# A four-layer kernel on eight cores: a bank of its own for the last attention unit, a reordered projection, a later table load, biases as matrix rows, and no filler matmuls in two layers

## The chip, the cores and the metric

One Trainium2 chip runs the same program on its 8 cores; each core has one image of 16x16 positions and 192 channels. The engines named here are PE (TensorE: matmuls and their weight loads, shown as PE and PEld), DVE (VectorE), ACT (ScalarE), POOL (GpSimd) and SP, whose queue issues most of the transfers. PE writes only to the banks of the PSUM memory (eight, called bank 0 to 7), and ACT and DVE read them. The metric is the device time of the slowest core in microseconds (us); less is better.

## What is computed

Four layers follow each other, and only the input and the result leave the chip.

```python
x = _L0_conv_ref(x, ...)   # windowed attention with relative positions, then an MLP
x = _L1_conv_ref(x, ...)   # layernorm, 192 -> 12 -> 192 with a swish gate, residual
x = _L2_conv_ref(x, ...)   # 2-D FFT, two block-diagonal complex layers, softshrink, inverse FFT, residual
x = _L3_conv_ref(x, ...)   # as L0, with weights of its own
# L2, per frequency and block:
o1 = relu(compl_mul_add(sub, w1) + b1)
o2 = softshrink(compl_mul_add(o1, w2) + b2, 0.01)
```

## The kernel before

Every engine has a list of instructions written out by hand; the lists are tied together by semaphores only, so an instruction that waits holds up all that stands behind it on its engine. The tokens are two tiles (t = 0, 1) of 128, and channels go in two halves (c = 0, 1) of 96.

**Attention (L0 and L3).** `front_pe` and `front_act` make queries, keys and values. In L0, `front_act` loads ACT's table for Exp right behind the normalised input (line 912) and then copies the queries `qT` out of PSUM; PE's relative-position products (L475) wait for `qT`. The scores are worked off in 16 units (two for each of 8 pairs): PE makes scores (L541, L558), DVE finds the maximum (L780), ACT takes exponentials (L952), PE transposes the result into a bank `PT[u]` (L578), and DVE or ACT copies it out (`save_pt`, L376). `PT` alternates between banks 4 and 6, so `transposes` waits until unit u - 2 has been copied. After the last unit, 15, come the corner outputs (L633), the turned inverse sums (L594), outputs (L619, L604), and the projection (L642): four products, `projection(t, n)` for token tile t and output group n, in the order (0,0), (1,0), (0,1), (1,1). DVE multiplies the second output group by the inverse sums in two halves (L838), and `projection(0, 1)` needs the first. Then DVE adds the residual and makes the second layernorm's statistics. `border_values_act` (L943) on ACT waits for POOL to fill padded values (L397), which waits for the transfer of a bias vector to all partitions (`along`).

**L1** (`bottleneck`). Two transposes for each token tile, PE's product with 12 columns (L1029), a gate on ACT and DVE (L1046, L1055), PE's transform of the hidden values (L1035), a copy on DVE (L1057), and the part added to the spectrum (L1063). **L2** (`fourier`). For each half c: ACT copies the spectrum (L1149), PE multiplies with the first layer's weights (`mix`, L1096 to L1099), ACT adds the bias and takes Relu in two passes, real and imaginary (L1153), PE multiplies with the second layer's weights, ACT adds the second bias in two passes (L1159), DVE clips (L1167) and subtracts (L1170), PE transposes (L1134), DVE copies (L1173), and PE makes the inverse transform (L1141). `add_to_image` (L1068), two products, puts L1's own output into the same banks.

**Fillers.** `keep_warm(n, bank)` (L191) issues n matmuls of 128x128 zeros that nobody reads. There are two such calls in `bottleneck`'s `pe_part` and two in `fourier`'s, 2, 2, 3 and 2 matmuls; each is two instructions in the trace. Others stand at the start, in each attention layer behind the first transposes and around the second layernorm, and ahead of L3; those remain.

Of the kernel before, what the change touches and what calls it, by code (L numbers as in the profile page):

```python
# [14 lines left out]
ALU = mybir.AluOpType  # L15
# [55 lines left out]
for _name, _n in (("ident", 128), ("vectors", 2 * len(VECTORS)), ("q_masks", 4), ("rel_masks", 2), ("L0_k_b", 2), ("L3_k_b", 2), ("L0_b1", FT), ("L3_b1", FT),   # L71
                  ("L2_biases", 8)):
    START[_name] = (sum(n for _, n in START.values()), _n)
# [38 lines left out]
def build(nc, a, out):  # L112
    with ExitStack() as ctx:
# [167 lines left out]
        def attention_block(L, first, stored):  # L281
# [72 lines left out]
            PT = [ps[0:HALF, (4, 6)[u % 2], :] for u in range(UNITS)]  # L354
# [207 lines left out]
            def transposes(pe, u):  # L562
                if u in BORDERS:
                    for done in border_ready:
                        pe.wait_ge(done, BORDERS.index(u) + 1)
                else:
                    pe.wait_ge(exp_done, u + 1)
                if u == 1:

                    pe.wait_ge(q_ready, max(Q_ORDER.index((0, slot)) for slot in range(3)) + 1)  # L570
                if u >= 2:
                    pe.wait_ge(pt_saved[by_vector(u - 2)], saves(u - 2, by_vector(u - 2)))
                is_full = UNIT_ORDER[u][0] == "full"
# [75 lines left out]
            def attention_pe(pe):  # L649
# [254 lines left out]
            def front_act(act):  # L904
# [90 lines left out]
        def bottleneck():  # L995
# [22 lines left out]
            def pe_part(pe, spectrum_of_x, dft):  # L1018
# [5 lines left out]
                keep_warm(2, G_BANK)  # L1024
# [7 lines left out]
                keep_warm(2, G_BANK)  # L1032
# [41 lines left out]
        def fourier(x_ready, add_to_spectrum, add_to_image):  # L1074
# [4 lines left out]
            fw = sb("L2_weights", [CH, 2, 2, 3, CH])  # L1079
            fb = constants("L2_biases", CH).rearrange("p (n c t) -> p n c t", n=2, c=2)  # L1080
            spec, spec1, spec2, clip = [sb(n, [CH, 2, 2 * MODES]) for n in ("spectrum", "mixed_1", "mixed_2", "clipped")]
            specT = sb("spectrum_T", [MH, 3, C])
            loaded, negated = sem("L2_loaded"), sem("L2_negated")
# [5 lines left out]
            m2, r2 = sem("L2_layer2"), sem("L2_layer2_saved")  # L1089
# [25 lines left out]
            def pe_part(pe):  # L1115
                pe.wait_ge(negated, 1)
                for c in range(2):
                    add_to_spectrum(pe, c, ps[0:CH, F_BANKS[c], 0:2 * MODES]).then_inc(f_mm, 1)
                for c in range(2):
                    pe.wait_ge(f_ev, c + 1)  # L1120
                    mix(ps[0:CH, M1_BANKS[c], 0:2 * MODES], 0, c, spec[:, c, :]).then_inc(m1, 1)
                for c in range(2):
                    pe.wait_ge(r1, 2 * c + 2)
# [13 lines left out]
                keep_warm(2, IDLE_BANK)  # L1137
# [7 lines left out]
            def act_part(act):  # L1145
                act.wait_ge(loaded, 16 * len(loads))
                for c in range(2):
                    act.wait_ge(f_mm, c + 1)
                    nc.scalar.copy(spec[:, c, :], ps[0:CH, F_BANKS[c], 0:2 * MODES]).then_inc(f_ev, 1)  # L1149
# [36 lines left out]
            return dict(negate_pool=negate_pool, pe=pe_part, spectrum_of_x=spectrum_of_x, dft=dft, act=act_part, dve=dve_part,  # L1186
# [10 lines left out]
        with nc.Block() as block:  # L1197
# [35 lines left out]
            def _(pool):  # L1233
# [9 lines left out]
                pool.wait_ge(ones_by_pool_set, 2)  # L1243
                A0["N1"].wait_normalised(pool, TILES - 1)
# [81 lines left out]
def layout(inputs):  # L1326
# [37 lines left out]
    blocks = np.zeros((4, BS, 2, 2, 2, 4, BS), np.float32)  # L1364
    for n in range(2):
# [3 lines left out]
    shared["L2_weights"] = blocks.reshape(CH, 4, 2 * CH)  # L1369
    a["L2_biases"] = np.stack([a[f"L2_conv_b{n}"].reshape(2, CH, 2) for n in (1, 2)]).transpose(2, 0, 1, 3)  # L1370
# [22 lines left out]
```

## Time and profile before

| | |
|---|---|
| median of the runs | 122.88 us (lowest 122.87) |
| profiled execution, its own time | 123.14 us |
| its span (slowest core, core 2) | 121.3 us; all cores 120.3 to 121.3 |
| busy on core 2 | PE 111.9 us (92%), PEld 90.5 (75%), ACT 74.8 (62%), DVE 64.8 (53%), POOL 38.5 (32%) |
| chain that ended last | PE 57%, ACT 12%, DVE 10%, DMA 7%, SP's queue 6% of the span |
| granted TensorE clock | 1.00 in every stretch of core 2 |

The span is the time between the first and the last instruction of a core; 1.84 us of the execution's own time lie outside it. A busy PE is not a PE at its peak: each matmul's record contains the time to its last result, while the next one streams already. A granted clock of 1.00 stands for 2.4 GHz, 0.50 for 1.2 GHz.

### The profile page before, as it was taken

What the parts mean: (1) busy time and instruction counts of PE and PEld (TensorE: products, weight loads), DVE (VectorE), ACT (ScalarE), POOL (GpSimd) and SP (SyncE); (2) the same over time, 40 slices, a digit from 0 to 9 for tenths busy, and PEclk for the clock granted to TensorE, in tenths of its full rate; (3) what the DMA queues carried; (4) which work ended last, traced back from release to release, by engine and by line L of the source; (5) the groups of instructions that cost most, each with busy time, mean ns of one, the idle gap of its engine ahead of it and who ended that gap; (6) DMA issues with size and microseconds to landing.
All of it is one profiled execution on the core that took longest, in us unless ns stands there. A gap on an engine that the chain in (4) does not pass through costs nothing.

```text
span 121.3 us, 3376 instructions; the slowest of 8 cores (120.3 to 121.3 us)
## 1 busy us (share of the span) xinstructions
PE 111.9 (92%) x1310; PEld 90.5 (75%) x1310; DVE 64.8 (53%) x181; ACT 74.8 (62%) x235; POOL 38.5 (32%) x103
## 2 busy tenths in 40 slices
PE   6988999689999989999899988999999999989991
PEld 6987987466677869985567978889666676868980
DVE  5843377768783760055303473437778976491011
ACT  4258386999895374362546027829999976547330
POOL 8599804107231079016700002570104351000000
DMA  4529349800059900229500000000000000000002
GB/s 100 114 38 178 90 80 216 190 6 0 5 92 247 198 30 24 39 33 280 151 0 0 5 0 0 0 0 5 3 0 5 0 5 0 8 0 0 0 0 65
DMA packets 6677, 6.70 MB, mean 55 GB/s; under 512 B 707, under 2 KB 5956, under 8 KB 6662
## 3 DMA queue, kind: packets, MB, share of 16 engines
q1 hardware_dynamic: 6470, 6.37, 24.0%
q8 instruction: 10, 0.16, 0.6%
q10 hardware_dynamic: 192, 0.12, 0.4%
q14 instruction: 5, 0.04, 0.1%
HBM read 6.29 MB, written 0.20 MB: 53 GB/s over the span
## 4 chain that ended last, share of the span: by engine, by line
PE 57%; ACT 12%; DVE 10%; DMA 7%; SPq 6%; issue 4%; POOL 1%; ACTq 0%; POOLq 0%
PE ps L710 9%; PE ps L578 7%; DMA vectors_along_channels<-in_along 7%; SPq L196 6%; PE ps L703 6%; ACT probs L952 5%; PE ps L541 5%; PE ps L604 4%; PE ps L512 3%; PE ps L558 2%; DVE L_ln_stats L222 2%; PE ps L642 2%; ACT xnT L265 2%; DVE x_n L248 2%; PE ps L1096 2%
## 5 line engine op out<-in xcount | busy, mean ns | idle before, releaser
L952 ACT ACTIVATE probs<-ps,neg_max 112x196 f32<-112x196 f32 (+1 forms) x64 | 26.6, 453 | 0.5 <-DVE neg_max L780 0.5
L780 DVE TENSOR_REDUCE neg_max<-ps 112x2 f32<-112x392 f32 (+1 forms) x32 | 16.7, 560 | 4.8 <-PE ps L541 3.3
L578 PE MATMUL ps<-constants_and_vectors,probs 112*98 112x112 f32 (+1 forms) x128 | 16.9, 268 | 1.2 <-ACT probsT L376 1.1
L578 PEld LDWEIGHTS ps<-constants_and_vectors,probs 112*98 112x98 f32 (+1 forms) x128 | 12.1, 127 | 5.8 <-issue 4.2
L952 ACT ACTIVATION_READ_ACCUMULATOR probs<-ps,neg_max 112x1 f32 (+1 forms) x64 | 15.1, 236 | 0.0
L191 PE MATMUL ps<-idle_operand 128*128 128x128 f32 x90 | 13.9, 304 | 1.0 <-DVE idle_operand L1301 1.0
L191 PEld LDWEIGHTS ps<-idle_operand 128*128 128x128 f32 x90 | 12.8, 217 | 1.0 <-DVE idle_operand L1301 1.0
L201 ACT ACT_TABLE_LOAD x9 | 11.5, 1283 | 1.3 <-PEq L1384 1.2
L710 PE MATMUL ps<-xnT,L_w 96*128 96x256 f32 x48 | 11.9, 383 | 0.2
L376 DVE COPY probsT<-ps 98x448 f32<-98x448 f32 (+1 forms) x16 | 10.0, 633 | 2.0 <-PE ps L578 2.0
L541 PE MATMUL ps<-k_pair,q_pair 64*112 64x196 f32 x96 | 10.5, 345 | 0.0
L897 DVE TENSOR_TENSOR x_res<-x_res,ps 128x192 f32<-128x192 f32 x4 | 1.4, 355 | 17.0 <-PE ps L703 17.0
L974 ACT ACTIVATE hT<-ps,constants_and_vectors 128x256 f32<-128x256 f32 x12 | 5.6, 470 | 7.5 <-PE ps L710 7.5
L710 PEld LDWEIGHTS ps<-xnT,L_w 96*128 96x128 f32 x48 | 8.8, 190 | 1.4 <-ACT xnT L265 0.6
L376 ACT COPY probsT<-ps 98x448 f32<-98x448 f32 (+1 forms) x16 | 8.8, 559 | 1.4 <-PE ps L578 1.3
L703 PE MATMUL ps<-L_w,hT 128*128 128x192 f32 x48 | 9.5, 330 | 0.0
L265 ACT ACTIVATE xnT<-ps,constants_and_vectors 96x128 f32<-96x128 f32 x10 | 4.5, 454 | 7.7 <-PE ps L258 7.7
L541 PEld LDWEIGHTS ps<-k_pair,q_pair 64*112 64x112 f32 x96 | 7.4, 172 | 2.4 <-issue 1.5
L785 POOL TENSOR_SCALAR probs<-probs,border_inv 128x196 f32<-128x196 f32 x8 | 7.2, 902 | 6.3 <-DVE border_inv L790 6.0
L703 PEld LDWEIGHTS ps<-L_w,hT 128*128 128x128 f32 x48 | 8.2, 190 | 0.8 <-ACT hT L974 0.4
L229 ACT ACTIVATE L_ln_std<-L_ln_moments,epsilon 128x1 f32<-128x1 f32 x8 | 2.2, 292 | 9.8 <-DVE L_ln_moments L224 9.8
L388 POOL COPY k_pair<-constants_and_vectors 32x1176 f32<-32x1176 f32 (+1 forms) x8 | 7.3, 914 | 2.3 <-DVE x_n L248 1.9
(121 smaller groups left out, 190.3 us busy)
## 6 DMA issues: line engine op xcount, KB each, us to landing
L_w<-in_L_conv_mlp_w SPq DMA_DIRECT2D x4, 576.0 KB, 8.0
k_pair<-in_key_onehot SPq DMA_DIRECT2D x6, 98.0 KB, 3.0
L_w_qkv<-in_L_qkv SPq DMA_DIRECT2D x2, 192.0 KB
L_w_proj<-in_L_proj SPq DMA_DIRECT2D x2, 192.0 KB, 5.7
L_rel_pos<-in_L_rel_pos SPq DMA_DIRECT2D x15, 24.5 KB, 2.1
L_w_qkv<-in_L_qkv SPq DMA_DIRECT2D x2, 144.0 KB, 3.4
vectors_along_channels<-in_along SPq DMA_DIRECT2D x1, 288.0 KB, 4.5
dft<-in_dft SPq DMA_DIRECT2D x1, 288.0 KB, 5.4
```

The lines of the kernel that those rows point to most:

```text
L191: nc.tensor.matmul(ps[:, bank, 0:128], idle[:, :], idle[:, :], start=True, stop=True)
L196: queue.dma_start(dst, src).then_inc(done, 16)
L201: nc.scalar.activation(unused[:, n:n + 1], epsilon[:, 0:1], function)
L376: copy(probsT[:, u, 0:cols], PT[u][:, 0:cols]).then_inc(pt_saved[by_vector(u)], 1)
L388: nc.gpsimd.tensor_copy(k_pair[rows, slots, 1:WINDOWS, :].rearrange("c s w k -> c s (w k)"), k_bias[rows, 0:n].rearrange("c (s o) -> c s o ...
L541: mm = nc.tensor.matmul(S[bank][0:QHALF, t, :], q_pair[rows, par, slot, QHALF * t:QHALF * t + QHALF], k_pair[rows, slot, 0, :], start=True ...
L578: mm = nc.tensor.transpose(PT[u][:, at:at + q], probs[0:q, u % RING, t, HALF * k:HALF * k + HALF], start[0:q, 0:q])
L703: return nc.tensor.matmul(ps[:, Y_BANKS[t], 0:C], hT[:, f, 128 * t:128 * t + 128], w2[:, f, :], start=f == 0, stop=f == FT - 1)
L710: mm = nc.tensor.matmul(ps[:, H_BANKS[f % 3], 0:TOK], w1[:, k, 128 * f:128 * f + 128], xnT[0:CH, k, :], start=k == 0, stop=k == 1)
L780: nc.vector.tensor_reduce(neg_max[0:rows, u % RING, :], S[s_bank(u)][0:rows, :, :], AXX, ALU.max, negate=True).then_inc(max_done, 1)
L785: op(probs[:, u % RING, t, :], probs[:, u % RING, t, :], border_inv[:, u % RING, t:t + 1], None, ALU.mult).then_inc(border_ready[t], 1)
L952: ex = nc.scalar.activation(probs[0:rows, u % RING, t, :], S[s_bank(u)][0:rows, t, :], ACT.Exp, bias=neg_max[0:rows, u % RING, t:t + 1], a ...
```

## The change

Six things are different.

1. `PT` of the last unit lies in bank 2, and its transposes no longer wait for unit 13's copy.
2. The projection's order is (0,0), (0,1), (1,0), (1,1).
3. In L0 the Exp table is loaded behind the first four masked queries instead of ahead of the copies of `qT`.
4. L2's biases are a 97th row of its weights, met by a row of ones and zeros in `spectrum` and `mixed_1`, which POOL writes once in L0 (four small memsets). ACT's Relu is one pass for each half without a bias; the second layer has no ACT pass, and DVE clips and subtracts straight from PSUM. The row of weights is one more transfer of 3 KB, and the constants' transfer is 8 columns narrower.
5. `add_to_image` stands between the two groups of transposes instead of ahead of them.
6. The four `keep_warm` calls of L1 and L2 are gone.

```diff
-            PT = [ps[0:HALF, (4, 6)[u % 2], :] for u in range(UNITS)]
+            PT = [ps[0:HALF, (4, 6)[u % 2] if u < UNITS - 1 else 2, :] for u in range(UNITS)]
...
-                if u >= 2:
+                if 2 <= u < UNITS - 1:
                     pe.wait_ge(pt_saved[by_vector(u - 2)], saves(u - 2, by_vector(u - 2)))
...
                 projection(pe, 0, 0)
-                pe.wait_ge(corner_saved, 1)
-                projection(pe, 1, 0)
 
             def mlp_pe(pe):
                 pe.wait_ge(o_saved, OUTS)
                 projection(pe, 0, 1).then_inc(proj_done, 1)
+                pe.wait_ge(corner_saved, 1)
+                projection(pe, 1, 0)
...
                 if first:
                     N1.save_act(act, [1])
-                    load_table(ACT.Exp, 1)
...
                 for n in range(1, len(Q_ORDER) - 2):
                     masked_act(act, n)
+                if first:
+                    load_table(ACT.Exp, 1)
                 act.wait_ge(v_product, 1)
...
                 N.transposes_pe(pe, 1)
-                keep_warm(2, G_BANK)
                 N.wait_saved(pe)
...
                 mm.then_inc(h_product, 1)
-                keep_warm(2, G_BANK)
                 pe.wait_ge(gated, 1)
...
-            fw = sb("L2_weights", [CH, 2, 2, 3, CH])
+            fw = sb("L2_weights", [CH + 1, 2, 2, 3, CH])
...
-                     (fw[:, :, :, 0:2, :].rearrange("p n c t o -> p (n c) (t o)"), a["L2_weights"])]
+                     (fw[0:CH, :, :, 0:2, :].rearrange("p n c t o -> p (n c) (t o)"), a["L2_weights"][0:CH]),
+                     (fw[CH:CH + 1, :, :, 0:2, :].rearrange("p n c t o -> p (n c) (t o)"), a["L2_weights"][CH:CH + 1])]
...
+            def bias_rows_pool(pool):
+
+                for n, tile in enumerate((spec, spec1)):
+                    for part in range(2):
+                        if n or part:
+                            pool.wait_ge(rows_set, 2 * n + part)
+                        nc.gpsimd.memset(tile[CH:CH + 1, :, part * MODES:(part + 1) * MODES], 1.0 - part
+                                         ).then_inc(rows_set, 1)
...
-                    if c == 0:
-                        pe.wait_ge(f_ev, 2)
+                    if c == 1:
                         for t in range(TILES):
                             add_to_image(pe, t, ps[:, Y_BANKS[t], 0:C])
-                    else:
-                        keep_warm(3, IDLE_BANK)
                     pe.wait_ge(shr, c + 1)
...
                     mm.then_inc(tr, 1)
-                keep_warm(2, IDLE_BANK)
                 pe.wait_ge(sT, 2)
...
-                    for t in range(2):
-                        nc.scalar.activation(spec1[:, c, t * MODES:(t + 1) * MODES],
-                                             ps[0:CH, M1_BANKS[c], t * MODES:(t + 1) * MODES], ACT.Relu,
-                                             bias=fb[:, 0, c, t:t + 1]).then_inc(r1, 1)
-                for c in range(2):
-                    act.wait_ge(m2, c + 1)
-                    for t in range(2):
-                        nc.scalar.activation(spec2[:, c, t * MODES:(t + 1) * MODES],
-                                             ps[0:CH, M2_BANKS[c], t * MODES:(t + 1) * MODES], ACT.Identity,
-                                             bias=fb[:, 1, c, t:t + 1]).then_inc(r2, 1)
+                    nc.scalar.activation(spec1[0:CH, c, :], ps[0:CH, M1_BANKS[c], 0:2 * MODES], ACT.Relu).then_inc(r1, 1)
...
-                    dve.wait_ge(r2, 2 * c + 2)
-                    nc.vector.tensor_scalar(clip[:, c, :], spec2[:, c, :], -SHRINK, SHRINK, ALU.max, ALU.min
+                    dve.wait_ge(m2, c + 1)
+                    nc.vector.tensor_scalar(clip[:, c, :], ps[0:CH, M2_BANKS[c], 0:2 * MODES], -SHRINK, SHRINK, ALU.max, ALU.min
                                             ).then_inc(cl, 1)
                     dve.wait_ge(cl, c + 1)
-                    nc.vector.tensor_tensor(spec2[:, c, :], spec2[:, c, :], clip[:, c, :], ALU.subtract).then_inc(shr, 1)
+                    nc.vector.tensor_tensor(spec2[:, c, :], ps[0:CH, M2_BANKS[c], 0:2 * MODES], clip[:, c, :], ALU.subtract).then_inc(shr, 1)
...
                 pool.wait_ge(ones_by_pool_set, 2)
+                pool.wait_ge(rel_zeroed[0], 1)
+                pool.wait_ge(A0["rel_pos_zeroed"], 2)
+                F["bias_rows_pool"](pool)
+                pool.wait_ge(F["rows_set"], 4)
                 A0["N1"].wait_normalised(pool, TILES - 1)
```

What the change moves on PE at the end of L0's attention is shown by these rows of its list (minus: before, plus: now; the names are destination, operands, and in brackets the semaphores waited for). First the transposes of units 14 and 15 and the corner outputs behind them:

```order
 L578 MATMUL ps<-constants_and_vectors,probs 98x112 [waits L0_pt_saved_dve,L0_exp_done]
 L578 MATMUL ps<-constants_and_vectors,probs 98x112 x3
-L578 MATMUL ps<-constants_and_vectors,probs 98x112 [waits L0_pt_saved_act,L0_exp_done]
+L578 MATMUL ps<-constants_and_vectors,probs 98x112 [waits L0_exp_done]
 L578 MATMUL ps<-constants_and_vectors,probs 98x112 x3
 L633 MATMUL ps<-probsT,v_win 32x4 [waits L0_pt_saved_dve,L0_pt_saved_act]
```

Unit 15's first transpose has lost its wait for ACT's copy; the corner outputs keep theirs. A little further on PE, the four projections, with the fillers that stay behind them:

```order
 L642 MATMUL ps<-L_w_proj,oT 128x192 [waits L0_outputs_saved,L0_projection_loaded]
+L642 MATMUL ps<-L_w_proj,oT 128x192 [waits L0_outputs_saved]
 L642 MATMUL ps<-L_w_proj,oT 128x192 [waits L0_corner_outputs_saved]
-L642 MATMUL ps<-L_w_proj,oT 128x192 [waits L0_outputs_saved]
 L642 MATMUL ps<-L_w_proj,oT 128x192 [waits L0_corner_outputs_saved,L0_outputs_saved]
 L191 MATMUL ps<-idle_operand 128x128 x7
```

The product that finishes tile 0 has moved from third to second place. In L2, PE's list from the end of the second layer's products (L1097, L1099) to the inverse transform (line numbers of the change differ: its L1141 is the transposes, L1067 `add_to_image`, L1147 the inverse transform):

```order
 L1097 MATMUL ps<-mixed,L_weights 96x144
 L1099 MATMUL ps<-mixed,L_weights 96x144
-L1068 MATMUL ps<-L_weights,L_hid_T 128x192 x2
-L1134 MATMUL ps<-constants_and_vectors,mixed 96x96 x3
-L191 MATMUL ps<-idle_operand 128x128 x3
-L1134 MATMUL ps<-constants_and_vectors,mixed 96x96 x3
-L191 MATMUL ps<-idle_operand 128x128 x2
-L1141 MATMUL ps<-spectrum_T,idft 128x192 x6
+L1141 MATMUL ps<-constants_and_vectors,mixed 96x96 x3
+L1067 MATMUL ps<-L_weights,L_hid_T 128x192 x2
+L1141 MATMUL ps<-constants_and_vectors,mixed 96x96 x3
+L1147 MATMUL ps<-spectrum_T,idft 128x192 x6
```

`add_to_image` has moved behind the first transposes, into the place of three fillers, and the two fillers ahead of the inverse transform are gone.

## Rows read from the trace of the kernel before

**Rows 1.** Timeline, core 2, L0: start us, duration us, instruction, [idle before <-releaser].
```profile
19.99 1.20 POOL L397 COPY v_win<-vectors_along_channels 98x192 f32<-98x192 f32 x4 [5.03 <-DMA vectors_along_channels<-in_along]
...
21.28 0.98 ACT L943 COPY v_win<-ps 28x192 f32<-28x192 f32 x3 [1.01 <-POOL v_win L397]
```
**Rows 2.** Timeline, core 5, the same instruction on ACT.
```profile
20.71 0.96 ACT L943 COPY v_win<-ps 28x192 f32<-28x192 f32 x3
```
**Rows 3.** Timeline, core 2: second tile's queries and relative positions, L0, then L3.
```profile
8.21 1.41 PEld L459 LDWEIGHTS ps<-xnT,L_w_qkv 97*128 97x128 f32 x12 [0.31 <-ACT xnT L265]
...
10.30 1.56 PEld L475 LDWEIGHTS ps<-L_rel_pos,qT 128*32 128x32 f32 x64 [0.68 <-DMA L_rel_pos<-in_L_rel_pos]
...
74.97 1.41 PEld L459 LDWEIGHTS ps<-xnT,L_w_qkv 97*128 97x128 f32 x12 [0.31 <-ACT xnT L265]
...
76.66 1.56 PEld L475 LDWEIGHTS ps<-L_rel_pos,qT 128*32 128x32 f32 x64 [0.27 <-issue]
```
**Rows 4.** Timeline, core 2: a one-row memset, and POOL's first padded keys.
```profile
1.10 0.27 DVE L1303 MEMSET xnT<- 1x256 f32 x1
...
5.71 3.84 POOL L388 COPY k_pair<-constants_and_vectors 32x1176 f32<-32x1176 f32 x4 [1.43 <-DVE x_n L248]
```
**Rows 5.** Timeline, core 2: the last unit's end in L0; last row L3.
```profile
35.69 0.23 ACT L952 ACTIVATION_READ_ACCUMULATOR probs<-ps,neg_max 112x1 f32 x1
...
35.84 1.06 ACT L376 COPY probsT<-ps 98x512 f32<-98x512 f32 x2
...
36.54 0.37 PEld L578 LDWEIGHTS ps<-constants_and_vectors,probs 112*98 112x98 f32 x4 [0.44 <-issue]
...
101.71 0.37 PEld L578 LDWEIGHTS ps<-constants_and_vectors,probs 112*98 112x98 f32 x4 [0.43 <-issue]
```
**Rows 6.** Tile `oT`, core 2, 36 to 41 us: duration ns min/median/max, first and last start.
```profile
L642 PE MATMUL ps<-L_w_proj,oT x8: 326/326/430, 39.1 to 40.4; 128*128 128x192 f32 x8
...
L838 DVE TENSOR_TENSOR oT<-ps,inverse_image x2: 280/286/291, 39.2 to 39.5; 128x128 f32<-128x128 f32 x2
```
**Rows 7.** Chain that ended last, core 2, L2: start us, duration us, what.
```profile
64.89 0.49 PE ps L1096 x2
...
65.87 0.84 PE ps L1068 x4
...
67.79 0.26 PE ps L1134 x3
```
**Rows 8.** Groups by form, 55 to 75 us: busy us, mean ns | idle before.
```profile
L1159 ACT ACTIVATE mixed<-ps,constants_and_vectors 96x144 f32<-96x144 f32 x4 | 1.3, 372 | 0.7 <-PE ps L1099 0.7
...
L1170 DVE TENSOR_TENSOR mixed<-mixed,clipped 96x288 f32<-96x288 f32 x2 | 0.9, 454 | 0.1
L1173 DVE COPY spectrum_T<-ps 96x288 f32<-96x288 f32 x2 | 0.9, 450 | 0.3 <-PE ps L1134 0.3
...
L1167 DVE TENSOR_SCALAR clipped<-mixed 96x288 f32<-96x288 f32 x2 | 0.6, 306 | 5.1 <-ACT mixed L1159 5.1
```
**Rows 9.** Timeline, core 2: what L1's transform (L1035) waits for.
```profile
58.49 0.18 DVE L1055 TENSOR_TENSOR L_hid<-ps,L_gate 128x24 f32<-128x24 f32 x1 [1.41 <-ACT L_gate L1046]
```
**Rows 10.** Chain that ended last, core 2, L1.
```profile
58.23 0.54 PE ps L191 x4
58.77 1.11 PE ps L1035 x4
...
60.50 0.71 PE ps L1063 x2
```
**Rows 11.** PE by stretch: us, busy (x), clock, DMA, GB/s; core 2, then core 1's end.
```profile
56.40:58.70 2.30, 1.23 (x8) 1.00 1.05 262
...
120.00:120.50 0.50, 0.00 (x0) 0.51 0.00 0
```
**Rows 12.** Line L191's matmuls at the start (core 1) and at 40 us (core 2).
```profile
L191 PE MATMUL ps<-idle_operand x13: 371/421/579, 1.0 to 3.8; 128*128 128x128 f32 x13
...
L191 PE MATMUL ps<-idle_operand x14: 273/276/276, 40.5 to 42.0; 128*128 128x128 f32 x14
```

More of the change, by code:

```diff
@@ L71 @@
 for _name, _n in (("ident", 128), ("vectors", 2 * len(VECTORS)), ("q_masks", 4), ("rel_masks", 2), ("L0_k_b", 2), ("L3_k_b", 2), ("L0_b1", FT), ("L3_b1", FT),
-                  ("L2_biases", 8)):
+                  ):
     START[_name] = (sum(n for _, n in START.values()), _n)
@@ L1077, in fourier @@
             idft = sb("idft", [MH, 3, TOK])
-            fw = sb("L2_weights", [CH, 2, 2, 3, CH])
-            fb = constants("L2_biases", CH).rearrange("p (n c t) -> p n c t", n=2, c=2)
-            spec, spec1, spec2, clip = [sb(n, [CH, 2, 2 * MODES]) for n in ("spectrum", "mixed_1", "mixed_2", "clipped")]
+            fw = sb("L2_weights", [CH + 1, 2, 2, 3, CH])
+            spec, spec1 = sb("spectrum", [CH + 1, 2, 2 * MODES]), sb("mixed_1", [CH + 1, 2, 2 * MODES])
+            spec2, clip = sb("mixed_2", [CH, 2, 2 * MODES]), sb("clipped", [CH, 2, 2 * MODES])
             specT = sb("spectrum_T", [MH, 3, C])
-            loaded, negated = sem("L2_loaded"), sem("L2_negated")
+            loaded, negated, rows_set = sem("L2_loaded"), sem("L2_negated"), sem("L2_bias_rows_set")
             loads = [(dft[:, :, :], a["dft"].rearrange("(t p) m -> p t m", p=128)),
                      (idft[:, :, :], a["idft"].rearrange("(k p) t -> p k t", p=MH)),
-                     (fw[:, :, :, 0:2, :].rearrange("p n c t o -> p (n c) (t o)"), a["L2_weights"])]
+                     (fw[0:CH, :, :, 0:2, :].rearrange("p n c t o -> p (n c) (t o)"), a["L2_weights"][0:CH]),
+                     (fw[CH:CH + 1, :, :, 0:2, :].rearrange("p n c t o -> p (n c) (t o)"), a["L2_weights"][CH:CH + 1])]
             f_mm, f_ev = sem("L2_spectrum"), sem("L2_spectrum_saved")
             m1, r1 = sem("L2_layer1"), sem("L2_layer1_saved")
-            m2, r2 = sem("L2_layer2"), sem("L2_layer2_saved")
+            m2 = sem("L2_layer2")
             cl, shr = sem("L2_clipped"), sem("L2_shrunk")
@@ L1118, in pe_part @@
                     add_to_spectrum(pe, c, ps[0:CH, F_BANKS[c], 0:2 * MODES]).then_inc(f_mm, 1)
+                pe.wait_ge(rows_set, 4)
                 for c in range(2):
@@ L1122, in pe_part @@
                 for c in range(2):
-                    pe.wait_ge(r1, 2 * c + 2)
+                    pe.wait_ge(r1, c + 1)
                     mix(ps[0:CH, M2_BANKS[c], 0:2 * MODES], 1, c, spec1[:, c, :]).then_inc(m2, 1)
                 for c in range(2):
-                    if c == 0:
-                        pe.wait_ge(f_ev, 2)
+                    if c == 1:
                         for t in range(TILES):
                             add_to_image(pe, t, ps[:, Y_BANKS[t], 0:C])
-                    else:
-                        keep_warm(3, IDLE_BANK)
                     pe.wait_ge(shr, c + 1)
@@ L1148, in act_part @@
                     act.wait_ge(f_mm, c + 1)
-                    nc.scalar.copy(spec[:, c, :], ps[0:CH, F_BANKS[c], 0:2 * MODES]).then_inc(f_ev, 1)
+                    nc.scalar.copy(spec[0:CH, c, :], ps[0:CH, F_BANKS[c], 0:2 * MODES]).then_inc(f_ev, 1)
                 for c in range(2):
                     act.wait_ge(m1, c + 1)
-                    for t in range(2):
-                        nc.scalar.activation(spec1[:, c, t * MODES:(t + 1) * MODES],
-                                             ps[0:CH, M1_BANKS[c], t * MODES:(t + 1) * MODES], ACT.Relu,
-                                             bias=fb[:, 0, c, t:t + 1]).then_inc(r1, 1)
-                for c in range(2):
-                    act.wait_ge(m2, c + 1)
-                    for t in range(2):
-                        nc.scalar.activation(spec2[:, c, t * MODES:(t + 1) * MODES],
-                                             ps[0:CH, M2_BANKS[c], t * MODES:(t + 1) * MODES], ACT.Identity,
-                                             bias=fb[:, 1, c, t:t + 1]).then_inc(r2, 1)
+                    nc.scalar.activation(spec1[0:CH, c, :], ps[0:CH, M1_BANKS[c], 0:2 * MODES], ACT.Relu).then_inc(r1, 1)
             def dve_part(dve, next_norm):
                 for c in range(2):
-                    dve.wait_ge(r2, 2 * c + 2)
-                    nc.vector.tensor_scalar(clip[:, c, :], spec2[:, c, :], -SHRINK, SHRINK, ALU.max, ALU.min
+                    dve.wait_ge(m2, c + 1)
+                    nc.vector.tensor_scalar(clip[:, c, :], ps[0:CH, M2_BANKS[c], 0:2 * MODES], -SHRINK, SHRINK, ALU.max, ALU.min
                                             ).then_inc(cl, 1)
                     dve.wait_ge(cl, c + 1)
-                    nc.vector.tensor_tensor(spec2[:, c, :], spec2[:, c, :], clip[:, c, :], ALU.subtract).then_inc(shr, 1)
+                    nc.vector.tensor_tensor(spec2[:, c, :], ps[0:CH, M2_BANKS[c], 0:2 * MODES], clip[:, c, :], ALU.subtract).then_inc(shr, 1)
                 for c in range(2):
@@ L1184, in dve_part @@
                         next_norm.normalise_dve(dve, 0)
-            return dict(negate_pool=negate_pool, pe=pe_part, spectrum_of_x=spectrum_of_x, dft=dft, act=act_part, dve=dve_part,
+            return dict(negate_pool=negate_pool, bias_rows_pool=bias_rows_pool, rows_set=rows_set, pe=pe_part, spectrum_of_x=spectrum_of_x, dft=dft, act=act_part, dve=dve_part,
                         weights=(loads, loaded), y_added=y_added)
@@ L1364, in layout @@
     blocks = np.zeros((4, BS, 2, 2, 2, 4, BS), np.float32)
+    biases = np.stack([a[f"L2_conv_b{n}"].reshape(2, CH, 2) for n in (1, 2)]).transpose(0, 1, 3, 2)
     for n in range(2):
@@ L1368, in layout @@
             blocks[b, :, n, :, :, b, :] = w[:, b].transpose(1, 0, 3, 2)
-    shared["L2_weights"] = blocks.reshape(CH, 4, 2 * CH)
-    a["L2_biases"] = np.stack([a[f"L2_conv_b{n}"].reshape(2, CH, 2) for n in (1, 2)]).transpose(2, 0, 1, 3)
+    shared["L2_weights"] = np.concatenate([blocks.reshape(CH, 4, 2 * CH), biases.reshape(1, 4, 2 * CH)])
     a["vectors"] = np.concatenate([pairs(columns[n]) for n in VECTORS], 1)
```

## The prediction

> **What bounds the kernel now.** I read the granted clock first, then the chain that ended last, then the timeline of the places that the diff touches, and last the groups by form. The clock is 1.00 in every stretch of the slowest core, so all durations below are at 2.4 GHz unless I say otherwise. The chain belongs to PE for 57% of the span; the rest is handovers, in which PE waits for ACT, DVE or a transfer. A gain is to be had only in such a handover, and a loss only in one or in PE's speed. The profiled execution took 123.14 us, 0.26 more than the median of 122.88; I sum changes and take them from the median. All rows are of core 2, the slowest, unless another is named.
>
> **Exp table later (change 3).** From the second tile's keys and queries to the first relative positions (L459 to L475) L0 takes 10.30 - 8.21 = 2.09 us, and L3, which has no table load there, 76.66 - 74.97 = 1.69 [rows 3]. So up to 0.40 us of PE's start can move forward. But later in L0 on core 2, ACT stands 1.01 us behind POOL's padded values, and POOL stands 5.03 us behind the transfer of a bias vector [rows 1]. A transfer does not come earlier because PE does. What starts 0.40 us earlier waits 0.40 us longer there. On core 5 the same instruction waits for nothing [rows 2], so other cores may keep the gain; the time is the slowest core's. I take 0, with 0 to 0.40 as bounds.
>
> **Memsets and the extra transfer (change 4, set-up).** The nearest row for a memset of one row is DVE's 0.27 us [rows 4]; four on POOL are about 1.1 us. They stand ahead of the padded keys, where POOL idles 1.43 us [rows 4], so they cost nothing. Without that cover, 1.1 us on POOL would push the padded keys, which PE's scores read. The transfer of 3 KB is for weights that L2 reads after 60 us; one more issue on its queue is hidden. Bounds 0 and a loss of 0.3, where the memsets take longer than the gap.
>
> **Last unit (change 1).** PE idles 0.44 us in L0 and 0.43 in L3 before unit 15's transposes [rows 5]. The exponentials they read end at 35.69 + 0.23 = 35.92, ahead of that idle time (from 36.10 to 36.54), so the only thing left there is the wait for unit 13's copy, which started at 35.84 and whose first part takes half of 1.06. The bank removes that wait. The corner outputs still need the same copy, and it is over by 36.4, when the moved transposes (0.37) end near 36.5. I take 0.40 in each layer, 0.80 together (bounds 0.60, where the corner outputs catch part of it, and 0.87).
>
> **Projection order (change 2).** DVE's addition for the first tile follows `projection(0, 1)`, the third product before and the second now. PE's L642 shows eight passes, two for each product, with starts from 39.1 to 40.4 [rows 6]: the sixth pass, which ends the third product, is over near 40.4, and now it is the fourth. What the second product needs is `oT`'s first half, saved when the first L838 ends, 39.25 + 0.29 = 39.54 [rows 6]; the first product (two passes from 39.12) covers most of the time until then. With a handover of 0.3 (I take less than the 0.44 of rows 5, since weights can be ready) and a pass of 0.33 [rows 6], it ends near 40.2. That is 0.2 in each layer, 0.4 together, bounds 0 and 0.4 in each: nothing, if the second product waits for `oT` as long as the third one took.
>
> **L2 (changes 4 and 5).** The second layer's mix of half 1 starts at 64.89, so half 0's sums are in PSUM then, and it ends at 65.87, where `add_to_image` starts (0.84); half 1's transposes end at 67.79 + 0.26 = 68.05 [rows 7]. Before, ACT's passes (0.37 each) stood between half 0's sums and DVE's clip, and DVE was idle for them [rows 8]. They go, and DVE clips from PSUM. The clip from SBUF took 0.31, a copy from PSUM of the same shape 0.45, the subtraction 0.45 [rows 8]; I take 0.45 for both operations, since the new operand is PSUM's. With 0.06 to start, half 0 is ready at 64.89 + 0.06 + 0.90 = 65.85, as the mix ends. Its transposes run to about 66.3 and `add_to_image` fills 66.3 to 67.1, while DVE does half 1 from 65.93 to 66.84; so half 1's transposes begin at 67.1, as PE comes free, and take about 0.3 to 67.4. That is 68.05 - 67.40 = 0.65. With a clip of 0.31 nothing changes, as PE is then what comes last: bounds 0.5 and 0.7. The Relu in one pass gains nothing by itself, since the mix of half 1 covers it for half 0.
>
> **Fillers (change 6), as work.** The chain names L191 for 0.54 us ahead of the transform L1035 [rows 10]. But DVE's gate product ends at 58.49 + 0.18 = 58.67 [rows 9] and L1035 starts at 58.77 on the chain, so the wait for DVE would be there without them. I take 0 (bound 0.05 gained). The three and the two in L2 stand in waits as well, one of which change 5 fills with `add_to_image`.
>
> The sum is 0.80 + 0.40 + 0.65 = 1.85 us: 122.88 - 1.85 = **121.0**, if the clock stays.
>
> **The clock.** From 56.4 to 58.7 PE is busy 1.23 us of 2.30 with the fillers among it [rows 11]; without them hardly more than L1's 12-column products stand there, between long waits for ACT and DVE. The trace shows that the clock does fall behind such a gap: core 1 is at 0.51 in the stretch after its last matmul [rows 11]. At 1.2 GHz a filler took 421 ns, at 2.4 GHz 276 [rows 12]; as these records contain a fixed part, a stream of them shows it better: 13 in the 2.8 us from 1.0 to 3.8, against 14 in 1.5 us, so twice as long. Once fallen, the clock stayed low for at least these 2.8 us though fillers ran back to back. The same 2.8 us from L1035 on, 58.7 to 61.5, hold 1.11 + 0.71 us of PE on the chain [rows 10] and the start of the first mix; with waits for copies taken out, about 2.1 us of them are PE. At half speed 2.8 us do 1.05 us less of such work. I take a loss of 1.0 (bounds 0, and 2.1 if the low level lasts twice as long): 121.0 + 1.0 = **122.0**.
>
> The Trainium skill speaks on both sides. "TensorE: Matmul & The Clock Gate", section "A second HAM failure mode: psum-queue depth-cycling", has the clock oscillate where PE idles briefly but often between groups of matmuls; by it the fall comes, and 122.0 stands. The same page's "Why this matters for your kernels" has it drop for long idle gaps between bursts; by that L1's handovers do not count, and 121.0 stands. In this trace nothing fell while the fillers were there; no row of before shows L1 without them.
>
> **The rivals.** *The clock stays, 121.0* (chance 0.30). For it: the kernel has other handovers without fillers and 1.00 all through. Against it: without the fillers' 0.54 on the chain [rows 10] the stretch from 56.4 keeps little more than half of its PE work. *The clock stays, and the front gains too, 120.6*: as before, and 0.40 from the later table, which holds if the vector's transfer lands earlier for some reason or another core becomes the slowest (0.14). Against it stands the 5.03 us wait [rows 1]. *The fall lasts, slower than before*: the low level goes on from L1 through L2, whose waits (copies L1149, Relu, DVE's clip) break up PE's work again, into L3's front. It is slower than before once the low clock costs more than 1.85 us, which is some 5 us at this share of PE work; slower by over 2% once it costs 1.85 + 2.46 = 4.3 us, that is low from 58.7 past 70; then about 126 (0.06). For it: the waits of L2 are many; against it: with `add_to_image` moved PE's stream in L2 is denser than before. *The changes of order do nothing* because the corner outputs, DVE and PE's old order come to the same: then 122.88 - 0.65 + 1.0 = 123.2, which I count in the main case's 0.50, at its upper end.
>
> **How the numbers follow.** The likeliest is the fall with 122.0, chance 0.50 (its own range 121.4 to 123.1, by the loss of 0.4 to 2.1). The range for all, 120.4 to 123.1, leaves out the lasting fall, 0.06, some of the short fall's upper end, 0.05, and the best part of the third case, 0.08. Two per cent of 122.88 is 2.46 us, about what a measurement of this kernel can tell from no change: faster is below 120.42, slower above 125.34. Only the third case at its best, and the second with every term at its upper bound, go below: 0.12. Above is the lasting fall alone: 0.06. The rest, 0.82, is within.
>
> **What would show it.** The granted clock below 1.00 on some cores between 58 and 62, with L1035 and L1063 then near twice 1.11 and 0.71: the fall. 1.00 throughout: the first rival. PE's idle before unit 15's transposes down from 0.44 to under 0.1: the bank. L0's second-tile stretch at 1.7 instead of 2.1 with L943 waiting 1.4: the table gained nothing; L943 waiting 1.0 or less, it gained. Half 1's transposes ending about 2.5 us behind the start of half 1's second mix instead of 3.16 (64.89 to 68.05): L2. POOL's gap before the padded keys filled, with their start unchanged: the memsets are hidden. The prediction is wrong if the wait for the corner or `oT` takes over from the one removed, or if the low clock costs more than 2.1 us.

## The result, and the profile after

| | before | after |
|---|---|---|
| median | 123.27 us (lowest 122.87) | 127.19 us (126.38 to 127.75) |
| ratio | | 1.0337, 95% interval 1.0308 to 1.0365 |
| profiled execution, its own time | 123.14 us | 127.75 us |
| span of the slowest core | 121.3 us | 125.9 us |

A ratio, here and below, leaves out executions far above their kernel's fastest or with one die behind the other, so that one of 158.03 us counts in the median of the kernel before and not in the ratio, and a kernel whose clock falls now and then looks better by its ratio than by its highest time.

Slower by 3.4%, where 122.0 us was forecast and 120.4 to 123.1 was the range. The clock fell, as forecast, and it stayed low several times longer. All eight cores show it. Core by core, the span and the mean granted clock of the changed kernel:

```profile
core 3: 122.9 us, clock 0.972
core 4: 123.5 us, clock 0.959
core 5: 124.6 us, clock 0.945
core 6: 125.9 us, clock 0.932
```

A core's mean clock gives the time that it spent at 1.2 GHz: (1 - 0.972) x 122.9 / 0.5 = 6.9 us on core 3, (1 - 0.932) x 125.9 / 0.5 = 17.1 us on core 6. The order of the spans is the order of the clocks. The kernel's time is that of the worst of eight cores, and these were not alike in one execution. Where the low time lies on core 6 shows in PE's work by stretch (us from and to, length, PE busy and its count, granted clock, DMA share, GB/s):

```profile
56.00:57.50 1.50, 1.00 (x9) 1.00 0.67 211
57.50:59.50 2.00, 2.00 (x6) 0.51 0.00 0
62.00:64.00 2.00, 2.00 (x7) 0.50 0.00 0
66.00:68.00 2.00, 2.00 (x9) 0.55 0.00 0
68.00:71.00 3.00, 2.72 (x17) 1.00 0.00 0
71.00:74.00 3.00, 2.67 (x8) 0.53 0.00 0
74.00:78.00 4.00, 4.00 (x18) 0.50 0.00 0
78.00:80.00 2.00, 1.85 (x16) 0.99 0.00 0
```

There are two falls. The first follows L1's 12-column products (it begins between 57.2 and 59.7 us on the eight cores) and lasts, on core 6, through L2's first layer and half of its second. The clock comes back for some 3 us, in which PE ends the last mix, turns the halves of the spectrum and adds to the image. Then it falls again, and L2's inverse transform, the fillers behind it and L3's first transposes run at half speed. Core 3 and the two other cores above 0.95 had the first fall alone. From 48 to 72 us no wait of PE is longer than 0.55 us on any core. In the kernel before, PE on core 2 had waits of 0.66 and 0.69 us in L0, at 22 and 24 us, and kept 1.00, so the length of a single wait doesn't tell. The chain that ended last prices it (start, duration, what; L1034 and L1062 are before's L1035 and L1063):

```profile
57.39 1.99 PE ps L1034 x4
...
60.01 2.20 PE ps L1062 x4
...
66.30 0.96 PE ps L1096 x2
```

Against 1.11, 0.71 [rows 10] and 0.49 [rows 7]: the transform and the mix take about twice as long. L1062's piece holds two matmuls more than before's, so its ratio can't be read off.

The five other changes are there too. From core 6's timeline (start, duration, instruction, idle before):

```profile
4.80 0.73 POOL L1108 MEMSET spectrum<- 1x288 f32 x2 [0.51 <-DMA constants_and_vectors<-in_start]
5.58 0.81 POOL L1108 MEMSET mixed<- 1x288 f32 x2
6.46 3.85 POOL L388 COPY k_pair<-constants_and_vectors 32x1176 f32<-32x1176 f32 x4
...
9.05 1.42 PEld L459 LDWEIGHTS ps<-xnT,L_w_qkv 97*128 97x128 f32 x12 [0.31 <-ACT xnT L265]
...
10.73 1.36 PEld L475 LDWEIGHTS ps<-L_rel_pos,qT 128*32 128x32 f32 x56 [0.27 <-issue]
...
18.77 1.21 POOL L397 COPY v_win<-vectors_along_channels 98x192 f32<-98x192 f32 x4 [3.03 <-DMA vectors_along_channels<-in_along]
...
20.56 0.96 ACT L944 COPY v_win<-ps 28x192 f32<-28x192 f32 x3
...
35.00 0.75 PEld L578 LDWEIGHTS ps<-constants_and_vectors,probs 112*98 112x98 f32 x8 [0.19 <-issue]
```

The last two units' transposes are now one block of eight without the 0.44 us between [rows 5]. From L459 to L475 it is 10.73 - 9.05 = 1.68 us instead of 2.09 [rows 3]. ACT's L944 (before's L943) waits for nothing here. The four memsets take all of POOL's gap, 1.54 us where 1.1 was estimated, and the padded keys follow at 6.46 without idle time; PE isn't later for it, with 5.02 us from L475 to the first scores (L541) on core 6 as on seven of before's eight cores.

### The profile page after: what moved, and what is told of

It reads as the page before. It is cut to its first block, busy times and chain, and to the rows that moved or that the text cites. A ratio compares the mean times of both kernels' runs of the same rounds, so it can differ in the third digit from the quotient of the medians.

```text
span 125.9 us, 3339 instructions; the slowest of 8 cores (122.9 to 125.9 us)
## 1 busy us (share of the span) xinstructions
PE 118.6 (94%) x1292; PEld 94.9 (75%) x1292; DVE 65.7 (52%) x181; ACT 73.1 (58%) x229; POOL 40.1 (32%) x107
## 4 chain that ended last, share of the span: by engine, by line
PE 73%; ACT 14%; DVE 9%; issue 2%; ACTq 0%
PE ps L578 9%; PE ps L710 9%; ACT probs L953 8%; PE ps L703 6%; PE ps L191 5%; PE ps L541 4%; PE ps L604 4%; PE ps L459 3%; PE ps L1147 3%; PE ps L512 3%; PE ps L475 3%; ACT xnT L265 2%; PE ps L1096 2%; PE ps L485 2%; PE ps L558 2%; PE ps L258 2%
## 5 line engine op out<-in xcount | busy, mean ns | idle before, releaser
L191 PE MATMUL ps<-idle_operand 128*128 128x128 f32 x72 | 12.9, 342 | 1.0 <-DVE idle_operand L1302 1.0
L191 PEld LDWEIGHTS ps<-idle_operand 128*128 128x128 f32 x72 | 12.3, 256 | 1.1 <-DVE idle_operand L1302 1.0
L541 PE MATMUL ps<-k_pair,q_pair 64*112 64x196 f32 x96 | 10.5, 344 | 0.0
L541 PEld LDWEIGHTS ps<-k_pair,q_pair 64*112 64x112 f32 x96 | 7.4, 172 | 2.4 <-issue 1.5
L406 POOL COPY x_win<-xnT 96x56 f32<-96x56 f32 (+2 forms) x8 | 2.0, 283 | 21.3 <-ACT xnT L265 21.2
```

The lines of the kernel that those rows point to most:

```text
L191: nc.tensor.matmul(ps[:, bank, 0:128], idle[:, :], idle[:, :], start=True, stop=True)
L541: mm = nc.tensor.matmul(S[bank][0:QHALF, t, :], q_pair[rows, par, slot, QHALF * t:QHALF * t + QHALF], k_pair[rows, slot, 0, :], start=True ...
```

## The experiments

Each kernel ran in turn with the kernel before on the same chip, whose median was 123.0 us in all three sets. Where a kernel's clock falls on some cores in some executions only, the times scatter, so the lowest and highest are given. The kernel before isn't quite free of it either: one of its forty executions beside these, 125.02 us, has a core with a mean clock of 0.986.

**All fillers back.** To the changed kernel:

```diff
                 N.transposes_pe(pe, 1)
+                keep_warm(2, G_BANK)
                 N.wait_saved(pe)
...
                 mm.then_inc(h_product, 1)
+                keep_warm(2, G_BANK)
                 pe.wait_ge(gated, 1)
...
                     mm.then_inc(tr, 1)
+                keep_warm(2, IDLE_BANK)
                 pe.wait_ge(sT, 2)
```

> The changed kernel with fillers again at three of the four places: two and two in L1, two ahead of L2's inverse transform (the three have no place, since add_to_image fills their gap). Theory A (the missing fillers alone let the clock fall, and the other five changes gain what their rows say): the granted clock is 1.00 on every core between 50 and 80 us, and the time is 121.0 us, 1.9 below before (120.6 to 121.6). Rival B (the other changes shift PE's work so that the clock falls with or without fillers, or cost time themselves): 0.50 again for 7 us or more behind L1, and 124 to 127 us.

121.41 us (121.26 to 121.72), ratio 0.9868 (0.9806 to 0.9930). Run again with the last set: 121.22, ratio 0.9866 (0.9851 to 0.9881). No core of the profiled execution shows a low stretch before its last half microsecond. Two of the spans, the shortest and one of the longest:

```profile
core 1: 118.5 us, clock 1.000
core 2: 119.5 us, clock 1.000
```

and core 4 in one of the stretches at stake (us from and to, length, then busy time of PE, PEld, DVE, ACT, POOL, granted clock, DMA share, GB/s):

```profile
68.00:71.00 3.00, 2.36 (x18) 1.98 (x16) 2.44 (x9) 0.93 (x3) 0.00 (x0) 1.00 0.00 0
```

Six matmuls of zeros are worth 127.19 - 121.41 = 5.8 us. Theory A holds and rival B falls: the other changes gain, and the missing fillers turn it into a loss.

**The kernel before without its fillers.** All four `keep_warm` calls of L1 and L2 are taken out, nothing else.

> The kernel before without its nine fillers in L1 and L2, and nothing else changed. Theory A: the clock falls as in the changed kernel, in about the same stretches, and what it costs is the changed kernel's excess over 121.0, so 122.9 + 6.2 = 129 us (127.5 to 130.5). Rival B (the fall needs the other changes): 122.9 and a clock of 1.00.

129.21 us (128.26 to 138.33; the longest has four cores at 0.83 to 0.86), 6.2 us over before. Two of its cores in the execution of 128.26:

```profile
core 3: 123.6 us, clock 0.972
...
core 7: 126.5 us, clock 0.946
```

Core 7 is at 0.50 from 61.5 to 67.5 us and again from 71.5 to 78.0. The fall needs none of the other changes, and it costs the old order as much.

**L1's fillers only.** The first two of the three additions above.

> The changed kernel with L1's two and two fillers only. Theory A1 (L1's gap makes both falls, the second being a consequence of the first, since low-clock work arrives in pieces): the clock stays at 1.00 throughout and the time is 121.0 to 121.3. Theory A2 (each gap makes its own fall: L2's stretch ahead of the inverse transform, 68 to 71 us in the changed kernel, makes the second): 1.00 up to about 66 us, then one low stretch of some 3.4 us on some cores, and 122 to 123.5 us.

122.88 us (122.22 to 125.01), ratio 0.9976 (0.9939 to 1.0013). On the profiled execution five cores have one low stretch. PE on core 4:

```profile
60.00:64.00 4.00, 3.85 (x23) 1.00 0.00 0
66.00:68.00 2.00, 1.45 (x10) 1.00 0.00 0
68.00:71.00 3.00, 3.00 (x14) 0.56 0.00 0
72.00:76.00 4.00, 3.67 (x35) 1.00 0.01 4
```

The first fall is gone, the second is there: A2. In six of the other nine executions some core's mean clock is 0.972 or less, a low time of 6.8 us or more, and no trace shows where it lies. With one low stretch of (1 - 0.986) x 120.1 / 0.5 = 3.4 us, core 4's span is 120.1, against 118.8 on core 2, which has none.

**L2's fillers only.** The third addition alone.

> The changed kernel with the two fillers ahead of L2's inverse transform only. Both theories have the first fall, at 57 to 59.6 us, as in the changed kernel, 6.8 to 10.2 us long. A1 (the second fall follows from the first): the second fall is there on some cores and the time is 126 to 127.5. A2 (the second fall belongs to the gap that these two fillers sit in): no second fall on any core, 124 to 125.3 us, near the changed kernel's core 3 (122.9 span) and core 4 (123.5).

125.55 us (124.86 to 125.63), ratio 1.0178 (1.0109 to 1.0246). All eight cores of the profiled execution show 0.972. Core 0 by stretch, the columns as above:

```profile
56.00:60.00 4.00, 2.99 (x16) 1.77 (x17) 1.07 (x5) 1.82 (x4) 2.90 (x4) 1.00 0.60 147
60.00:64.00 4.00, 4.00 (x12) 2.47 (x11) 0.00 (x0) 1.19 (x3) 0.00 (x0) 0.54 0.00 0
64.00:67.00 3.00, 3.00 (x12) 2.61 (x11) 0.00 (x0) 0.41 (x1) 0.00 (x0) 0.50 0.00 0
67.00:72.00 5.00, 4.93 (x31) 4.00 (x31) 3.09 (x8) 0.00 (x0) 0.00 (x0) 0.99 0.00 0
```

The other half of the picture: the first fall, and no second, on all eight cores. In the other three executions three or four cores have 0.959, as much low time as the longest first fall above (10.2 us); no trace shows where it lies. So in the traces the two places fall separately, and each needs fillers of its own.

**Which of L1's two calls.** From the kernel with all fillers back, first the first call taken out, then the second instead.

> The kernel with all fillers back, less L1's first two (those ahead of the 12-column products). If the amount of PE work around L1 decides and the margin is small, the clock falls on some or all cores from 57 to 60 us on, for 3.4 to 6.8 us, and the time is 122.5 to 125; if the longest gap decides, which is the one the second two stand in (1.56 us from L1029 to L1035), it stays at 1.00 and the time is 121.4.

Without the first: 122.17 us (121.40 to 123.17), ratio 0.9942 (0.9904 to 0.9980); one core in eight falls in the profiled execution, and none in the one that took 121.40. The fall on that core, 2, begins at 61.6 us and lasts 3.4 us, in L2's mixes:

```profile
59.00:61.50 2.50, 2.17 (x10) 1.42 (x11) 0.37 (x2) 0.79 (x2) 0.00 (x0) 1.00 0.00 0
62.00:65.00 3.00, 3.00 (x11) 2.41 (x11) 0.00 (x0) 0.54 (x2) 0.00 (x0) 0.50 0.00 0
```

> The kernel with all fillers back, less L1's second two (those between the 12-column products and the transform). If the amount of PE work decides, the same as without the first two: 122.5 to 125. If the longest gap decides, the clock falls as without any in L1: 124.9 to 125.6.

Without the second: 124.01 us (123.91 to 124.33), ratio 1.0087 (1.0073 to 1.0102). Cores that fell and cores that didn't stand side by side:

```profile
core 0: 119.4 us, clock 1.000
core 1: 121.6 us, clock 0.972
```

The four cores that fell did so from 59 us on, for 6.9 us. Neither guess was clean: without the second call the time lies where the amount of PE work put it, and without the first between the two guesses. The call in the longer wait, 1.56 us from L1029 to L1035, matters most, but the other is needed as well. With one call in L1, the fall is a matter of chance for each core, and with eight cores it reached the kernel's time in four of five executions with the second call alone and in all six with the first.

**The Exp table where it was.** From the kernel with all fillers back.

```diff
                     N1.save_act(act, [1])
+                    load_table(ACT.Exp, 1)
...
-                if first:
-                    load_table(ACT.Exp, 1)
```

> The kernel with all fillers back and L0's Exp table loaded where it was before. The prediction's term (the 0.40 us in front are lost again behind a transfer on the slowest core): 121.4, no difference from 121.41. The rival (the 0.40 us count): 121.8, with 2.09 us from L459 to L475 in L0 instead of 1.68, and everything behind it later by 0.4.

121.72 us, ratio 0.9897 (0.9884 to 0.9910), 0.3 and 0.5 us over the two results of the kernel with all fillers back; its interval lies above that of the second of them. The second tile's keys and first relative positions on core 0:

```profile
8.56 1.41 PEld L459 LDWEIGHTS ps<-xnT,L_w_qkv 97*128 97x128 f32 x12 [0.31 <-ACT xnT L265]
...
10.66 0.62 PEld L475 LDWEIGHTS ps<-L_rel_pos,qT 128*32 128x32 f32 x25 [0.68 <-DMA L_rel_pos<-in_L_rel_pos]
```

2.10 us again. The transfer named for the wait isn't its cause, as only the table's place differs. The 0.4 us in front count, so the prediction's zero is wrong.

**`add_to_image` split**, an attempt at better: its first product stays between the two groups of transposes, its second follows them; L1's four fillers, none ahead of the inverse transform, two more ahead of L3.

```diff
-                        for t in range(TILES):
-                            add_to_image(pe, t, ps[:, Y_BANKS[t], 0:C])
+                        add_to_image(pe, 0, ps[:, Y_BANKS[0], 0:C])
...
                     mm.then_inc(tr, 1)
+                add_to_image(pe, 1, ps[:, Y_BANKS[1], 0:C])
                 pe.wait_ge(sT, 2)
...
-                keep_warm(3, 5)
+                keep_warm(5, 5)
```

> An attempt at better than either: the changed kernel with L1's two and two fillers, add_to_image split (first token tile between the two groups of transposes, second one behind the second group, in the time of DVE's copy), none ahead of the inverse transform, and the fillers ahead of L3 raised from three to five, in a wait for the layernorm. From the trace of the kernel with all fillers back: its second transposes wait 0.23 us behind add_to_image, which goes, so 121.41 - 0.2 = 121.2 if the clock stays. If the two fillers ahead of the inverse transform were what held the clock from 67 us, and real products of the same length in their place don't, a low stretch of 3.4 us shows on some cores, as with L1's fillers alone, and the time is 122.5 to 123.

123.14 us (121.92 to 124.36). On core 3, whose clock stayed up, the split does what it should: the second transposes (L1142) wait for DVE alone, and the inverse transform follows at 66.01.

```profile
65.01 0.25 PEld L1142 LDWEIGHTS ps<-constants_and_vectors,mixed 96*96 96x96 f32 x3 [0.30 <-DVE mixed L1169]
65.40 0.29 PEld L1069 LDWEIGHTS ps<-L_weights,L_hid_T 13*128 13x128 f32 x2
66.01 0.30 PEld L1149 LDWEIGHTS ps<-spectrum_T,idft 96*128 96x128 f32 x2 [0.32 <-DVE spectrum_T L1172]
```

From the first mix to the inverse transform that is 6.17 us instead of 6.42. But six of the eight cores fall, four of them once, from 66 us or later, and two both from 62 and from 69. Real products that are moved, not added, don't replace the fillers ahead of the inverse transform, and the two more ahead of L3 come after the fall has begun.

**Single fillers in the split kernel's waits.** With the two extra fillers ahead of L3 taken out again, one filler ahead of the second transposes and one ahead of the inverse transform; in the other kernel two more, ahead of L1063's product and ahead of the first mix. The kernel with all fillers back ran beside them:

> The kernel with all fillers back once more, as the measure for the runs beside it: 121.4 us, no low clock.

> The same with only the two single fillers ahead of the second transposes and of the inverse transform. PE's work between 59 and 66 us is then nearly that of the kernel with all fillers back: 121.2 if the margin there holds, and 122 to 124 if it was already thin.

> The split of add_to_image that lost to a falling clock, now with L1's two and two fillers and four single ones, each in a wait that the trace shows: ahead of the hidden values' product with the spectrum (0.56 us), ahead of the first mix (0.54), ahead of the second transposes (0.3) and ahead of the inverse transform (0.3). If fillers in L2's own waits are what was missing, the clock stays at 1.00 on all cores, and the 0.25 us that the split won from first mix to inverse transform show in the time: 121.15 against 121.4. If not, some cores have a low stretch of 3.4 us between 62 and 70, and 122 to 124.

121.22 us for the kernel with all fillers back; 121.43 (121.06 to 123.43), ratio 0.9875 (0.9851 to 0.9898), with the two, one core falling in the profiled execution, from 63 us on, in L2's mixes; 121.70, ratio 0.9896 (0.9884 to 0.9909), with the four, and no core falling. The clock can be held this way, but the filler is no longer free: from first mix to inverse transform the two kernels take 6.51 and 6.54 us against the 6.17 of the split without them. These waits of 0.3 us are too short to hide one, and with the four the hoped 121.15 is missed by 0.55.

**`add_to_image` back ahead of both transposes**, from the kernel with all fillers back (`if c == 0` for `if c == 1`).

> The kernel with all fillers back and add_to_image ahead of both groups of transposes, as before. It tells apart the two parts of L2's term. If the move is what gains, the stretch from the first mix to the inverse transform goes back towards before's 6.86 us from 6.43, and the time to 121.8. If the gain is that of ACT's passes that are gone, the stretch is 6.4 to 6.6 and the time 121.4 to 121.6.

122.03 us (121.03 to 122.99), ratio 0.9907 (0.9866 to 0.9949). In the profiled execution, whose clock held, core 0 shows

```profile
64.55 0.62 PEld L1069 LDWEIGHTS ps<-L_weights,L_hid_T 13*128 13x128 f32 x4 [0.17 <-issue]
...
65.39 0.52 PEld L1143 LDWEIGHTS ps<-constants_and_vectors,mixed 96*96 96x96 f32 x6 [0.23 <-issue]
...
66.75 1.44 PEld L1150 LDWEIGHTS ps<-spectrum_T,idft 96*128 96x128 f32 x9 [0.37 <-DVE spectrum_T L1173]
```

and 6.28 us from the first mix to the inverse transform, 0.14 less than with the move. Both of its guesses are missed, on the better side. So at full clock the move loses, and the gain in L2 is that of ACT's passes. Its five executions without a fall took 121.03 to 121.65, four of them at most 121.19. But in the other five one core's mean clock is 0.986, and these took 122.4 to 123.0. With the move and the same fillers, no core fell in eight executions. By these counts, four of the eight from another chip, what the move seems to buy is a margin.

## Why the prediction was wrong, step by step

**The clock, direction: right.** The Trainium skill, "TensorE: Matmul & The Clock Gate", section "A second HAM failure mode: psum-queue depth-cycling", has frequent short idling of PE bring the clock down and up again; this trace agrees, with 0.51 from 57.5 us, 1.00 from 68 and 0.53 from 71 on core 6. The same page's "Why this matters for your kernels" warns of long idle gaps between bursts of matmuls; here PE's two waits ahead of the fall on core 6 were of 0.55 and 0.50 us, and the clock fell.

The two rows behind this step carry it less well than it reads. The 1.23 us of [rows 11] are the fillers' alone; all of PE's work in that stretch of the kernel before is

```profile
56.40:58.70 2.30, 2.20 (x18) 1.00 1.05 262
```

so with the fillers PE was hardly idle there. And core 1's fall at its end is not behind "such a gap": its last matmul had ended at 117.9 us, 2.1 us before. That the clock falls was a good guess more than a reading.

**The clock, size: the step that failed.** The prediction let the low level last the 2.8 us read off the fillers at the start [rows 12]; "and 2.1 if the low level lasts twice as long" was the bound of the loss. It lasted 6.9 to 10.2 us the first time, and 3.4 or 6.8 us more on the five cores that fell again, and all fillers back were worth 5.8 us where 1.0 had been the loss. The price for each low microsecond was nearly right: 1.05 / 2.8 = 0.38 predicted, and core 6's span of 125.9 us against 119.2 (the median of its die with all fillers back) over 17.1 us is 0.39.

Three things were missing. The start is no fall: its fillers are PE's first matmuls, that they ran at the lower level is read from their spacing alone (the profile's rows give 1.00 there), and "at least these 2.8 us" was a lower bound, taken as the size. L2's stretch ahead of the inverse transform was costed as covered by `add_to_image`, and it falls by itself. And the time is that of the worst of eight cores, where one typical core was priced. The rival that came near, the lasting fall with "about 126", had 0.06; what was held against it, that L2's stream had become denser, didn't hold, as L2 fell even with L1's fillers back. Its own mechanism is only half of what happened: the low level did go on from L1 into L2, but it ended there, and a second fall reached L3.

**Fillers as work on the path: right.** L1029 to L1035 takes 1.56 us with and without them, on every core.

**The terms at full clock.** Start to start of the weight loads on each core's timeline (the addition is DVE's), median of the eight cores:

| stretch | before | all fillers back | gained | predicted |
|---|---|---|---|---|
| L0, L459 to L475 | 2.09 | 1.68 | 0.41 | 0 |
| L0, first L541 to L633 | 20.57 | 20.15 | 0.42 | 0.40 |
| L0, L642 to tile 0's addition | 1.28 | 1.10 | 0.18 | 0.20 |
| L1063 to the first mix | 1.26 | 1.32 | -0.06 | |
| first mix to inverse transform | 6.86 | 6.42 | 0.44 | 0.65 |
| L3, L475 to L633 | 25.58 | 25.31 | 0.27 | 0.40 |
| L3, L633 to L642 | 2.06 | 2.14 | -0.08 | |
| L3, L642 to tile 0's addition | 1.28 | 1.11 | 0.17 | 0.20 |

The sum is 1.75; the kernel gained 1.6 to 1.8. The bank and the projection order are as predicted in L0. In L3 the bank shows 0.27, but in the profile of the second run with all fillers back five of the eight cores take 25.15 to 25.18 from L475 to L633, the whole 0.40. The table load was set to zero from a wait of core 2 [rows 1], and core 2 was the slowest in that execution because of that wait: its L633 comes at 37.06 us, the others' at 35.95 to 36.47. On the rest the 0.4 stays. The wait itself is real: in the profile of the second run with all fillers back, POOL waits 4.4 us for that transfer on cores 0 and 3, which are the slowest (119.7 and 119.9 us) of that kernel's longest execution, 121.68; the other three took 121.19 to 121.23. So it takes the gain in some executions, and zero was wrong for the median.

L2's term was too large in several small pieces. The chain that ended last with all fillers back (core 7), from the end of the second layer's mix of half 0 at 63.70:

```profile
63.72 0.47 DVE clipped L1167
...
64.21 0.47 DVE mixed L1170
...
64.72 0.45 PE ps L1143 x3
65.17 0.84 PE ps L1069 x4
66.01 0.40 PE ps L1143 x3
```

To the end of the second transposes that is 66.41 - 63.70 = 2.71 us, where the prediction's 67.40 - 64.89 = 2.51. The order is as predicted, with PE and not DVE last: on core 0 DVE has half 1 ready at 64.91 and PE's weights come at 65.22. Of the 0.20, half is the second transposes (0.40 on the chain instead of 0.3), the rest `add_to_image` (0.84 instead of 0.8) and handovers around DVE. The price of 0.45 for the clip was right: 0.45 on DVE in the same kernel.

What stays open: what in PE's work brings the clock down, as neither the longest gap nor the amount of work foretold the two runs on L1's calls; the up to 0.26 us that some cores lose between L633 and L642 in L3 (2.31 instead of 2.06; 0.14 on five cores of the kernel before without its fillers, none on the kernel before); and why the bank gains 0.27 on some cores there and 0.40 on others.

## What to carry to other kernels

A matmul that nobody reads can be the cheapest instruction of a kernel: read the granted clock of every stretch, on all cores, before one is taken out, and leave one in each stretch that waits, since neighbouring stretches fall separately. Price a falling clock by the longest low stretch that could follow and by the worst of the cores, not by one core's shortest. And when an order is changed inside such a stretch, its gain at full clock and its effect on the margin are two results: the move of `add_to_image` loses 0.14 us, and without it a core fell in five of ten executions.

## What the runs showed of the hardware

The fall is a matter of chance for each core: with one kernel and in one execution (L1's fillers only, 125.01 us), cores with 0, 3.4, 6.8 and 10 us at 1.2 GHz stand side by side, and spans follow at about 0.4 us for each. The next execution has other cores: core 0 of the changed kernel has a mean clock of 0.932 in one and 0.972 in the next. The start varies likewise: with all fillers back, core 1 reached the second tile's L459 at 8.32 us and core 2 at 9.08. Both begin with the same 22 matmuls of the start's fillers at 1.04 us, and these take 4.15 us on core 1 and 5.06 on core 2. POOL's one-row memsets took 0.4 us each, where DVE's took 0.27 [rows 4].
